# Cross-attention with rotary positions: strips of 32 rows, value tiles of 32 columns, query strips requested through ScalarE's queue

### Which function is being tuned?

```python
Q = (q @ W_q.T).reshape(B, T_q, 16, 16).transpose(0, 2, 1, 3)
K = (k @ W_k.T).reshape(B, T_k, 16, 16).transpose(0, 2, 1, 3)
V = (v @ W_v.T).reshape(B, T_k, 16, 16).transpose(0, 2, 1, 3)
Q, K = apply_rope(Q, cos_q, sin_q), apply_rope(K, cos_k, sin_k)
scores = jnp.einsum('bhqd,bhkd->bhqk', Q, K) / 4
attn = jax.nn.softmax(scores, axis=-1)
out = jnp.einsum('bhqk,bhkd->bhqd', attn, V)
x = layernorm(x + out.reshape(B, T_q, 256) @ W_o.T)
```

### Which lines change?

The query is projected at i = 3 of the batch before instead of i = 0, and its swap is issued before the key strips are. ScalarE issues the copies of the query strips, four at i = 0 and four at i = 1, behind its exponentials. The strips are used with 32 rows: `k_strip` is filled with ones and `q_strip` with zeros at the beginning, and because the scores by query now contain the 17th row too, which holds the negated maximum of three batches before, `add_old` sums the new value with that old one (zeros at first). The value tiles have 32 columns. The transpose of the maxima stands ahead of the next scores by query, the output projection behind the scores by key, and the loads of later stages' weights are issued at n = 2 instead of n = -1.

```diff
-        ones = buf.sb("ones", [STRIPS, KEEP * NQ * CTX])
-        v_one = buf.sb("v_one", [KC, 2, NC, H, DV])
-        neg_max = buf.sb("neg_max", [S, 2, STRIPS * NQ])
+        v_one = buf.sb("v_one", [KC, 2, NC, H, STRIP])
+        less_old = buf.sb("less_old", [S, 2, STRIPS * NQ])
+        neg_max = buf.sb("neg_max", [S, KEEP, STRIPS * NQ])
...
-            if i == 0 and is_batch(b + 2):
-                miscs += [("q", b + 2)]
...
+            if i == 3 and is_batch(b + 3):
+                miscs += [("q", b + 3)]
+            if i == 3 and is_batch(b + 1):
...
+            def place_k(b):
+                sp.wait_ge(k_ready, b + 1)
+                if b == 0:
+                    sp.wait_ge(ones_ready, 1)
+                if b >= KEEP:
+                    wait_pair(sp, ("key", (b - KEEP) * NQ + 3, 1))
                 for j in range(STRIPS):
                     for odd in range(2):
                         rows = slice(STRIP * j + D * odd, STRIP * j + D * odd + D)
-                        sp.dma_start(to[strip(j, D), b % KEEP, odd:NQ:2, :], source[rows]).then_inc(placed, 16)
-
-            def place_q(b):
-                sp.wait_ge(q_ready, b + 1)
-                if b >= KEEP:
-                    wait_pair(sp, ("key", (b - KEEP) * NQ + 3, 1))
-                place(b, qT, q_strip, q_placed)
-
-            def place_k(b):
-                sp.wait_ge(k_ready, b + 1)
-                if b >= KEEP:
-                    wait_pair(sp, ("key", (b - KEEP) * NQ + 3, 1))
-                place(b, kT, k_strip, k_placed)
+                        sp.dma_start(k_strip[strip(j, D), b % KEEP, odd:NQ:2, :], kT[rows]).then_inc(k_placed, 16)
...
-                if n == -1:
+                if n == 2:
                     for to, source in prefetch:
                         sp.dma_start(to, source).then_inc(prefetched, 16)
                 if i == 0 and is_batch(b + 2):
                     place_k(b + 2)
-                    swap_q(b + 2)
                 if i == 0 and is_batch(b + CONTEXTS) and b >= 0:
                     load_context(b + CONTEXTS)
-                if i == 1 and is_batch(b + 2):
-                    place_q(b + 2)
                 if i == 2 and is_batch(b + 3):
                     swap_k(b + 3)
                 if i == 3 and is_batch(b + 1):
                     place_max(b + 1)
+                if i == 3 and is_batch(b + 3):
+                    swap_q(b + 3)
...
-                    ins = nc.tensor.matmul(outs[j // 2][:S, j % 2, 0:CTX], q_strip[strip(j, D), b % KEEP, i, :],
-                                           k_strip[strip(j, D), b % KEEP, i, :], start=True, stop=True,
+                    ins = nc.tensor.matmul(outs[j // 2][:S, j % 2, 0:CTX], q_strip[strip(j, STRIP), b % KEEP, i, :],
+                                           k_strip[strip(j, STRIP), b % KEEP, i, :], start=True, stop=True,
...
-                                               k_strip[strip(j, AUG + 1), b % KEEP, i, t * KC:(t + 1) * KC],
-                                               q_strip[strip(j, AUG + 1), b % KEEP, i, :], start=True, stop=True,
+                                               k_strip[strip(j, STRIP), b % KEEP, i, t * KC:(t + 1) * KC],
+                                               q_strip[strip(j, STRIP), b % KEEP, i, :], start=True, stop=True,
...
-                        last = nc.tensor.matmul(ps_o[strip(j, DV), i * S:(i + 1) * S], v_one[:, b % 2, t, h, :],
+                        last = nc.tensor.matmul(ps_o[strip(j, STRIP), i * S:(i + 1) * S], v_one[:, b % 2, t, h, :],
...
-                wait_pair_taken(pe, ("query", b * NQ + 3, 1))
+                pe.wait_ge(max_ready, b + 1)
                 out = begin_misc(("max", b))
-                nc.tensor.transpose(out[:STRIPS * NQ, 0:S], neg_max[:, b % 2, :], ident[:S, :S]).then_inc(misc_raw, 1)
+                nc.tensor.transpose(out[:STRIPS * NQ, 0:S], neg_max[:, b % KEEP, :], ident[:S, :S]).then_inc(misc_raw, 1)
...
-            pe.wait_ge(zeroed, 1)
             for n in range(FIRST, END):
                 b, i = n // NQ, n % NQ
+                if i == 3 and is_batch(b + 1):
+                    turn_max(b + 1)
                 if is_quad(n + LEAD):
                     scores_by_query(n + LEAD)
-                if i == 0 and is_batch(b + 2):
-                    project_q(b + 2)
                 if i == 1 and is_batch(b - 1):
                     turn_back(b - 1)
                 if i == 2 and is_batch(b - 1):
@@ -1464,18 +1451,29 @@
                 if i == 2 and is_batch(b + 3):
                     project_k(b + 3)
                     project_xT(b + 3)
+                if i == 3 and is_batch(b + 3):
+                    project_q(b + 3)
                 if i == 3 and is_batch(b + 1):
-                    turn_max(b + 1)
                     project_v(b + 1)
+                if is_quad(n):
+                    scores_by_key(n)
                 if i == 3 and is_batch(b - 1):
                     project_out(b - 1)
-                if is_quad(n):
-                    scores_by_key(n)
                 if is_quad(n - 1):
...
+            def place_q(b, odd):
+                act.wait_ge(q_ready, b + 1)
+                if b == 0:
+                    act.wait_ge(zeroed, 2)
+                if b >= KEEP:
+                    wait_pair(act, ("key", (b - KEEP) * NQ + 3, 1))
+                for j in range(STRIPS):
+                    rows = slice(STRIP * j + D * odd, STRIP * j + D * odd + D)
+                    act.dma_start(q_strip[strip(j, D), b % KEEP, odd:NQ:2, :], qT[rows]).then_inc(q_placed, 16)
...
-                if i == 0 and is_batch(b + 2):
-                    take_q(b + 2)
                 if i == 2 and is_batch(b - 1):
                     take_oT(b - 1)
                 if i == 2 and is_batch(b + 3):
@@ -1541,12 +1537,17 @@
                     take_xT(b + 3)
                 if i == 3 and is_batch(b + 1):
                     take_max(b + 1)
+                if i == 3 and is_batch(b + 3):
+                    take_q(b + 3)
+                if i == 3 and is_batch(b + 1):
                     take_v(b + 1)
                 if is_quad(n):
                     exponentials(n, 0)
                     exponentials(n, 1)
                 if is_quad(n - 1) and (n - 1) % NQ == 3:
                     take_o((n - 1) // NQ)
+                if i < 2 and is_batch(b + 2):
+                    place_q(b + 2, i)
...
-                    wait_misc(dve, ("max", b - 2))
+                    dve.wait_ge(max_ready, b - 1)
                 first = 2 * half * NQ + i
-                nc.vector.tensor_reduce(neg_max[:, b % 2, first:first + NQ + 1:NQ],
+                nc.vector.tensor_reduce(less_old[:, b % 2, first:first + NQ + 1:NQ],
                                         banks(("query", n, half))[:S, :, 0:CTX], AX_X, ALU.max,
                                         negate=True).then_inc(pair_dve, 1)
+
+            def add_old(b):
+                wait_pair_taken(dve, ("query", b * NQ + 3, 1))
+                if b >= KEEP:
+                    wait_misc(dve, ("max", b - KEEP))
+                    dve.wait_ge(max_ready, b - KEEP + 1)
+                else:
+                    dve.wait_ge(zeroed, 2)
+                nc.vector.tensor_tensor(neg_max[:, b % KEEP, :], less_old[:, b % 2, :], neg_max[:, b % KEEP, :],
+                                        ALU.add).then_inc(max_ready, 1)
...
-            nc.vector.memset(ps_o[:], 0.0).then_inc(zeroed, 1)
+            nc.vector.memset(q_strip[:], 0.0).then_inc(zeroed, 1)
+            nc.vector.memset(neg_max[:], 0.0).then_inc(zeroed, 1)
             for n in range(FIRST, END):
                 b, i = n // NQ, n % NQ
                 if is_quad(n + LEAD):
                     row_max(n + LEAD, 0)
                     row_max(n + LEAD, 1)
+                    if (n + LEAD) % NQ == 3:
+                        add_old((n + LEAD) // NQ)
...
-                if i == 1 and is_batch(b + 2):
+                if i == 0 and is_batch(b + 2):
                     turn_q(b + 2)
...
-            nc.gpsimd.memset(ones[:], 1.0).then_inc(ones_ready, 1)
+            nc.gpsimd.memset(k_strip[:], 1.0).then_inc(ones_ready, 1)
```

More of the change, by code:

```diff
@@ L1193, in cross_attention_rope @@
         ones_ready, zeroed, passed, prefetched = (buf.sem(n) for n in ("ones_ready", "zeroed", "passed", "prefetched"))
-        ones_placed = buf.sem("ones_placed")
+        max_ready = buf.sem("max_ready")
         context_loaded = [buf.sem(f"context_loaded{i}") for i in range(CONTEXTS)]
@@ L1286, in swap_k @@
                     sp.dma_start(k_swap[odd:P:2], k_plain[1 - odd:P:2]).then_inc(k_swapped, 16)
-            def place(b, source, to, placed):
+            def place_k(b):
[4 more added lines that the diff above has]
+                    wait_pair(sp, ("key", (b - KEEP) * NQ + 3, 1))
                 for j in range(STRIPS):
@@ L1399, in scores_by_key @@
                     pe.wait_ge(max_placed, 16 * STRIPS * (b + 1))
-                if n == 0:
```

(1 more changed line is left out.)

### Where does the old version spend its time?

How to read it: one execution, slowest core, us unless ns; L and a number is a source line. 1 busy time by engine, 2 the same in 40 slices (tenths; PEclk the granted TensorE clock), 3 DMA queues, 4 the chain that set the end, 5 groups by cost and what they waited for, 6 DMA issues and landing times. The chain is left out here.

```text
span 2170.4 us, 47757 instructions
## 1 busy us (share of the span) xinstructions
PE 1856.5 (86%) x15940; PEld 1443.0 (66%) x15940; DVE 1346.0 (62%) x5243; ACT 1031.0 (48%) x3514; POOL 790.1 (36%) x1329
## 2 busy tenths in 40 slices
PE   4999999999647888888588799967888898888698
PEld 3676766767424555555588699955667676766587
DVE  2888888888523444543577566636776767777422
ACT  1555555555302333333433366637666666665143
POOL 2444444444301111110011233317666667667122
PEclk9999999999768999997799899988999999999899
DMA  8522323232223222220000000035666667665200
GB/s 256 180 91 99 120 94 124 85 106 100 77 70 92 55 60 65 56 51 8 1 2 1 1 2 2 2 84 134 160 156 152 153 148 171 147 157 126 82 16 18
DMA packets 215848, 190.21 MB, mean 88 GB/s; under 512 B 148360, under 2 KB 190228, under 8 KB 215604
## 3 DMA queue, kind: packets, MB, share of 16 engines
q1 hardware_dynamic: 199028, 138.00, 22.9%
q10 hardware_dynamic: 16576, 49.16, 8.6%
HBM read 94.42 MB, written 76.28 MB: 79 GB/s over the span
## 5 line engine op out<-in xcount | busy, mean ns | idle before, releaser
L2430 POOL TENSOR_SCALAR l1xa_probs<-l1xa_probs,l1xa_inverse,l1xa_gain 112x282 f32<-112x282 f32 (+2 forms) x768 | 341.0, 463 | 197.8 <-DVE l1xa_inverse L2357 197.8
L1559 DVE TENSOR_REDUCE l0xa_neg_max<-l0xa_ps_r 112x2 f32<-112x750 f32 x128 | 114.3, 936 | 174.4 <-PE l0xa_ps_r L1390 174.3
L2283 ACT ACTIVATE l1xa_probs<-l1xa_ps_s,l1xa_neg_max 112x282 f32<-112x282 f32 (+1 forms) x512 | 192.7, 389 | 0.0
L1053 DVE MATCH_REPLACE8 l0sa_left<-l0sa_top,l0sa_left 112x112 f32<-112x112 f32 x768 | 190.6, 260 | 0.3 <-issue 0.2
L2364 DVE COPY l1xa_probsT<-l1xa_ps_r 128x448 f32<-128x448 f32 x256 | 145.3, 609 | 18.4 <-PE l1xa_ps_r L2170 17.6
L2170 PE MATMUL l1xa_ps_r<-all_ident,l1xa_probs 112*96 112x112 f32 (+2 forms) x1024 | 133.1, 277 | 25.9 <-issue 13.5
L1051 DVE MAX8 l0sa_top<-l0sa_left 112x8 f32<-112x112 f32 x768 | 153.2, 262 | 0.0
L1102 POOL TENSOR_SCALAR l0sa_taken<-l0sa_left 112x448 f32<-112x448 f32 x64 | 85.3, 1333 | 178.7 <-DVE l0sa_left L1053 148.5
L2160 PE MATMUL l1xa_ps_s<-l1xa_kT,l1xa_q 64*112 64x375 f32 x512 | 108.4, 521 | 48.6 <-ACT l1xa_probs L2283 48.6
L2283 ACT ACTIVATE l1xa_probs<-l1xa_text,l1xa_neg_max 112x77 f32<-112x77 f32 x256 | 93.7, 366 | 108.6 <-DVE l1xa_neg_max L2349 108.6
L890 PE MATMUL l0sa_ps_c<-l0sa_audio,ctxp_w_k_audio 128*128 128x282 f32 x512 | 141.5, 407 | 2.0 <-ACT l0sa_values L1009 2.0
(11 more groups left out here) (259 smaller groups left out, 4377.8 us busy)
## 6 DMA issues: line engine op xcount, KB each, us to landing
scratch_k<-l0sa_keys SPq DMA_DIRECT2D x32, 750.0 KB, 4.1
l1xa_kT<-scratch_k ACTq DMA_DIRECT2D x64, 375.0 KB, 4.8
scratch_v_audio<-l0sa_values SPq DMA_DIRECT2D x32, 504.0 KB
scratch_rel<-l1xa_rel SPq DMA_DIRECT2D x32, 444.5 KB, 4.2
l1xa_v<-scratch_v_audio ACTq DMA_DIRECT2D x32, 384.0 KB
l1xa_skew<-scratch_rel SPq DMA_DIRECT2D x32, 269.5 KB, 5.8
scratch_spread<-l1xa_probs SPq DMA_DIRECT2D x64, 134.8 KB, 5.3
l0xa_context<-in_ctxT SPq DMA_DIRECT2D x16, 375.0 KB, 3.8
```

The lines of the kernel that those rows point to most:

```text
L1053: ins = nc.vector.match_replace(left[:, n % 2, i, :], top8[:, n % 2, i, r, :], source[:, n % 2, i, :], TAKEN)
L1559: nc.vector.tensor_reduce(neg_max[:, b % 2, first:first + NQ + 1:NQ], banks(("query", n, half))[:S, :, 0:CTX], AX_X, ALU.max, negate=True) ...
L2283: last = nc.scalar.activation(probs[:, n % PROBS, h, to:end], sources[j], ACT.Exp, bias=neg_max[:, n % 2, j, h:h + 1], accum_out=total[:, ...
L2430: last = nc.gpsimd.tensor_scalar(at, at, inverse[:, n % 2, j, h:h + 1], gain[:, j:j + 1], ALU.mult, ALU.mult)
```

### How long did it take before?

| what | value |
|---|---|
| time, median of 3 runs | 2193.06 us (2190.76 to 2203.31) |
| the profiled execution's own time | 2172.25 us |
| its span | 2170.4 us |
| TensorE busy over the span | 1856.5 us (86%) |
| VectorE, ScalarE, GpSimd busy | 62%, 48%, 36% |
| TensorE in 780 to 806 us (inside the changed stage) | 21.91 of 26 us busy, granted clock 0.93 |
| TensorE in 610 to 650 us (its beginning) | 16.95 of 40 us busy, granted clock 0.55 |

### What was predicted before the run?

TensorE was taken as the busy engine, idling 61.7 us for the query strips' copies. Terms -38 - 15 + 13 + 8 + 3 = -29 us gave 2164 us, expected between 2135 and 2195.

### Did it help?

New time over old: 0.9642, so faster.

The changed kernel took 2118.55 us (median of 4 runs, 2109.12 to 2124.72) against 2191.91 us (2190.27 to 2203.31) for the kernel before: a ratio of 0.9642, 95% interval 0.9604 to 0.9681. That is 73 us less, where the forecast of 2164 us was 29 less than the 2193.06 known for the kernel before, and its range ended at 2135. (The ratios in this document are those on record with their intervals; the quotients of the medians differ from them a little, 0.9665 here.)

The account below looks back on a forecast made before the run.

Parts of the forecast that it names:

- all 32 rows change no number of streamed columns: Strips in the changed stage: using 32 rows leaves the streamed columns the same, so no time was entered for it.
- The wait for the query strips: TensorE idle for the copies of qT, 61.7 us in the stage, was to go away for the most part.
- 38 us of steady waits: Steady batches: nearly all of 2.93 us of TensorE idling in each of 13 batches goes away.
- 15 of the 24 at the start: Start of the stage: of 24 us of idling left there, 15 us come back, nine at the first strip.
- What was to be given back: Three losses in the stage against the gain: 13 us at the row maxima, 8 us at exponentials, 3 us at value tiles.
- The query projection no longer fills the time of the row maxima: Old projection slot: TensorE waits about 0.9 us a batch for the first row maximum, 13 us in all.
- ScalarE's issues: Four copy issues, about 2.7 us, twice a batch make exponentials late by 0.6 us in some quads, 8 us in all.
- The wider value tiles: Value tiles of 32 columns instead of 17 load a little more slowly than 101 ns, 3 us in all.
- The second queue: Query strip copies issued from ScalarE, beside the key strips instead of behind them, share the 38 and 15 us gain.
- The prediction's way to the slower side: ScalarE blocks ahead of two exponentials a batch, each costing TensorE 2.5 us: 80 us more, 2236 us; slower given 0.12.

### Why was the prediction wrong?

The direction was right and the size was not: 29 us less were forecast, 73 us less were measured.

**The cause.** TensorE's clock, as much as its waits: of the 68.3 us that the stage is shorter, 32.2 us are the same matmuls done at a higher clock (0.94 in the mean instead of 0.84). The early query projection took away the wait for the query strips, and using all 32 rows of the strips kept the granted clock up in the quads that hold only strip work. Neither is worth much alone. With the changed order and 17 rows the kernel took 2161.7 us, ratio 0.988: the idle time of the stage was even lower (48.0 us), but TensorE was busy 382.7 us for work that takes 312.4 us in the changed kernel, because its clock fell to 1.2 GHz for 10 to 14 us in each steady batch. With 32 rows, and the query projected late and copied through one queue as before, it took 2174.3 us, ratio 0.994: the wait was back, and in 13 of 16 batches the clock fell behind it. Both together gave 0.964. Why rows that hold zeros keep the clock up is not shown.

**The step that failed: "all 32 rows change no number of streamed columns", and so have no price.** The streamed columns are indeed the same, and so is each duration at a given clock (0.92 us for the scores by key of a quad with 17 rows and with 32). But the rows decide how long the clock stays up. With value tiles of 32 columns and strips of 17 rows the kernel took 2170.5 us; with strips of 32 rows and value tiles of 17 columns 2113.1 us. The added query rows hold zeros, and they do this all the same. The prediction had no term for the clock at all. That the kernel with 17 rows came to 2161.7 us, near the forecast of 2164, does not bear it out: there 52.8 us less idle time and 38.1 us more busy time stood against each other in the stage.

**What the trace of the kernel before could have told.** In a steady batch, right behind the wait that ends at 798.18 us, the eight score instructions took 1.31 us instead of the 0.90 of the other quads, and the value projection behind them 3.95 us where the changed kernel needs 2.77. The wait of 2.93 us was therefore not worth 2.93 us in this batch but some 1.6 us more. The rule for this is in the Trainium skill, "TensorE: Matmul & The Clock Gate", section "HAM oscillation — how this bites in real kernels": a loop that waits for a DMA in every pass can lose the clock in every pass. The trace before agrees: its value projection took 3.4 us or more in 13 of 16 batches, 499 ns a matmul, and so does the kernel with 32 rows whose query was projected late again (521 ns), though there the clock stayed up behind two of the waits, those of 2.06 and 1.53 us. The kernel with strips of 17 rows in the changed order shows a fall for which no DMA wait is needed: there only strip work with pauses of 1.12 and 0.20 us came before it.

**The wait for the query strips: right.** The prediction let 38 us of steady waits go, and 15 of the 24 at the start. The wait fell from 61.7 to 10.0 us, 51.7 us. The first scores came 8.5 us earlier in the stage, where nine were forecast. The first scores by key came 21.7 us earlier (46.1 against 67.8 us into the stage), with less time at the low clock on the way.

**What was to be given back.** The query projection no longer fills the time of the row maxima: forecast 13 us, measured 17.9 us (9.0 to 26.9 us of waits for VectorE), with 1.12 us for one pause in a steady batch. With 17 rows in the same order this wait was 19.0 us, so about 8 us of the 17.9 came only with the 32 rows and the faster TensorE. ScalarE's issues: forecast 8 us; the scores by query waited 10.4 us for the exponentials where they had waited 9.3 before, and 7.1 with SyncE issuing the copies in the early order, so 1 to 3 us. The wider value tiles: forecast 3 us; their loads rose from 101 to 112 ns, and with tiles of 17 columns and strips of 32 rows the kernel took about the same time (ratio 0.965 against 0.964), so no cost of them is seen.

**The second queue** was credited with the gain together with the early projection. It is worth little: with one queue and the early projection the kernel took 2118.9 us, and its stage was 8.4 us longer. The prediction read the copies of the query strips as standing behind the key strips. In the trace before they did not: they were issued at 791.50 us, when the sum that makes their source had just ended. What stood behind the key strips was the swap, issued 3.03 us after its source was ready at 784.44:

```profile
784.08 0.36 ACT L1489 ACTIVATE l0xa_q_plain<-l0xa_ps_m 128x224 f32<-128x224 f32 x1 [1.53 <-PE l0xa_ps_m L1361]
...
787.47 1.23 SPq L1281 DMA_DIRECT2D l0xa_q_swap<-l0xa_q_plain  x2
...
790.81 0.66 POOL L1622 TENSOR_TENSOR l0xa_qT<-l0xa_q_cos,l0xa_q_sin 128x224 f32<-128x224 f32 x1 [8.20 <-DVE l0xa_q_sin L1568]
```

With two queues and the late projection the kernel took 2194.6 us: ScalarE issued eight copies in a row over 5.14 us, and a small copy behind them kept TensorE waiting 47.4 us in the stage. The prediction's way to the slower side, 2236 us, had ScalarE hold up the exponentials by its issues. That ScalarE's issues can hold TensorE up was right for this order; what was late was a copy, and the price of 2236 us was not reached.

**The account of the stage.** Of 68.3 us, 36.0 are idle time and 32.2 busy time. Idle: 51.7 us less for the query strips, 17.9 us more for the maxima, the rest small. Busy: 19.2 us in the value projection (499 to 381 ns), 8.1 us in the scores by query (620 to 554 ns), the rest spread. So the prediction's idle terms (38 and 15 us less, 13 and 8 us more: 32 us less) came near the 36.0 us; the 32.2 us of busy time are the term that it did not have. What lies between the 68 us of the stage and the 73 us of the medians is less than what the other stages vary by: they took 1725.0, 1745.8 and 1729.4 us in the profiled executions of the kernel before, the changed one and the one with 17 rows and 17 columns.

Left open: the earlier transpose of the maxima, the later output projection and the later weight loads were in all runs and not tried apart. Near the loads of later stages' weights TensorE waited 4.9 us once for the copies of the maxima before, and 3.3 us once for VectorE at 664.30 us after; that the loads caused either is not shown.

### What carries over to other kernels?

When TensorE's granted clock falls below 1 in the passes of a loop, price a wait with what comes behind it: look for the same operation at two durations and add the difference. Where matmuls use row tiles of 32 with fewer rows filled, fill them with zeros on one side before anything is moved; the matmuls took no longer for it at either level of the clock (here the old maximum in the 17th row also had to be added back once a batch), and whether it pays depends on the waits, so try it together with their removal. A new order that takes idle time away can lower the clock elsewhere: the order alone took 53 us of idling away and added 38 us of busy time. It also moved the query projection, which uses all 128 rows, out from between the strips' work; whether that lowered the clock was not tried by itself.

### What did the runs show of the hardware?

- The granted clock depends on more than idling. With 17 rows of each strip TensorE was busy 382.7 of 430.7 us (89%) at a mean granted clock of 0.76; with 32 rows, in the same order, 308.5 of 374.8 us (82%) at 0.95. The busier engine had the lower clock. The added rows held zeros in the query strips and ones in the key strips.
- Columns of the weights made no such difference: 0.95 with 17 and 0.94 with 32 at 32 rows, 0.76 with both at 17 rows. This was seen for the value tiles alone, where 125 rows are used.
- With 32 rows and TensorE waiting for the query strips in each batch the clock fell behind a wait of 2.46 us (value projection 4.54 us) and not behind one of 2.06 us (2.85 us).
- DMA issues on ScalarE hold up what stands behind them: eight issues took 5.14 us, about 0.64 us each, much as on SyncE (5.04 to 5.42 us for the same eight), and the next copy of ScalarE started after 5.64 us of idling.
